# Turning gathered expert rows by DMA instead of TensorE, from the third pair of tiles on

## The chip, the cores and the metric

The kernel runs on one core of a Trainium2 chip. The time is device microseconds of one execution; the kernel before was timed three times, 662.5, 662.75 and 664.67 us, so its median is 662.75 us. The profile is of one further execution, which took 664.2 us by the same clock.

## The reference, cut to what matters

One layer: cross-attention on a layer-normed `x`, added to `x`; then a feed-forward stage, added again. The change touches the routed experts of the second part. Each of the 2048 tokens (512 numbers) is sent to the best two of eight experts:

```python
logits = flat @ router_w.T
weights = jax.nn.softmax(logits, axis=-1)
top_w, top_idx = jax.lax.top_k(weights, TOPK)          # TOPK = 2 of 8
...
ge = jnp.einsum('nh,eih->nei', xb, wg)                 # bf16, 512 -> 352
ue = jnp.einsum('nh,eih->nei', xb, wu)                 # bf16, 512 -> 352
he = jax.nn.sigmoid(ge) * ue
de = jnp.einsum('nei,ehi->neh', he, wd)                # bf16, 352 -> 512
routed = (comb.astype(jnp.bfloat16)[:, :, None] * de).astype(jnp.float32).sum(axis=1)
return x + shared_out.reshape(Bs, Ss, Hs) + routed.reshape(Bs, Ss, Hs)
```

A shared expert (`shared_out`) is computed for every token as well.

## The kernel before, in words

The attention part comes first and takes most of the span. Then the tokens are routed: a slot is worked out for each token and expert, and the normed rows are stored to memory as bf16 (`scr_yr`). The slots fill 39 tiles of 128 rows (`NTILE`), each tile of one expert alone. The tiles are worked in pairs: pair j holds tiles 2j and 2j+1 (a = 0 and 1), there are 20 pairs (`NP`), and the last has one tile.

There is no scheduler. Every step is put into its engine's queue with a number, `pe.at(tb + j + .4 * a, mm)` and the like, and each queue is emitted in the order of those numbers; a pair is one unit. A pair goes through these steps:

- **Gather** (`gather_slots`, L1697, POOL). One indirect DMA for each tile fetches its 128 rows of 1 KB from `scr_yr` into `XS[j % 4]`. Two of the four buffers lie in the tensor named CT in the trace, two in SW. From pair 4 on it waits until pair j-4 has been turned out of its buffer. In the queue it stands at `tb + j - 3.1`, some three pairs ahead of use.
- **Turn** (`turn_slots`, L1720, PE; its evacuation L1736, ACT). Eight 128x128 transposes against `identb` write PSUM bank 6, and one copy of 128x1024 brings them to `XT[j % 2]` (in CT). Pair 0 has a form of its own (L1712).
- **Gate and up** (`gate_up`, L1762, PE): eight matmuls of 352 columns for each tile, with the turned rows as stationary operand and the expert's weights picked by a register. L1758 loads the next eight expert offsets at every fourth pair.
- **Tanh** (L1774, ACT) and **hidden** (L1784, DVE).
- **Turn hidden** (L1800, PE) and its evacuation (L1811, ACT).
- **Down** (`down`, L1825, PE): three matmuls of 512 columns; evacuation L1838 (DVE) into `YS[j % 4]`; then **place** (L1845, POOL), an indirect DMA that scatters the tile's rows into `scr_ys`.

At four places (`BETWEEN`, behind pairs 3, 7, 11 and 15) nine matmuls of the shared expert (`shared_down`, L1575) stand between the pairs. When all tiles are placed, SP reads the rows back (`fetch_rows`, L1872), ACT seeds banks with them (`seed`, L1883) or DVE adds them, the remaining shared-expert blocks are summed and the output is stored. SP has nothing else in its queue between the stores of the normed rows (L1627) and `fetch_rows`.

Of the kernel before, what the change touches and what calls it, by code (L numbers as in the profile page):

```python
# [18 lines left out]
NTILE = 39  # L19
# [9 lines left out]
NP = 20  # L29
# [3 lines left out]
NK = 55  # L33
IT = 1 / 8
WHOLE = 2
WARM = (3, 1)
SPLIT = ((-0.08, 0.19), (0.01, 0.39), (0.05, 0.43), (0.24, 0.31), (0.35, 0.4))

# [29 lines left out]
def xattn_moe(nc, x, ctx, mask, maskc, wqkv, bqk, bv, sg, su, sd, we, out):  # L68
# [10 lines left out]
    with stack:  # L79
# [3 lines left out]
        def sem(name):  # L83
            return stack.enter_context(nc.semaphore(name))
# [129 lines left out]
        XS = [v[:, 1024 * i:1024 * i + 1024].rearrange("p (a n) -> p a n", a=2) for v in (cf, free) for i in range(2)]  # L214
        XT = [cf[:, 2048 + 1024 * i:3072 + 1024 * i].rearrange("p (k n) -> p k n", k=4) for i in range(2)]
# [29 lines left out]
        s_ys = [sem(f"ys{i}") for i in range(4)]  # L245
        s_yr = [sem(f"yr{i}") for i in range(2)]
        s_xs = [sem(f"xs{i}") for i in range(4)]
        s_g = [sem(f"gth{i}") for i in range(len(LOADS))]
        row_load = {(c, i): n for n, (c, a, b) in enumerate(LOADS) for i in range(a, b)}
        pe, act, dve, pool, sp = (Queue() for _ in range(5))  # L250
# [932 lines left out]
        last = [("D", blk, nt) for blk in range(4) for nt in range(4)]  # L1183
# [9 lines left out]
        nb = len(BETWEEN)  # L1193
# [5 lines left out]
        tb = base + len(seq) * dt_ + 2  # L1199
# [350 lines left out]
        def shared_down(blk, nt):  # L1550
            item = ("D", blk, nt)
            seeded = last.index(item) >= LATE
            r = dq[item]
            bank = bank_of[item]

            def mm(e):
                if nt == 0:
                    e.wait_ge(s["h"], hq["G", blk, 1] + 1)
                    e.wait_ge(s["h"], hq["G", blk, 0] + 1)
                if item == last[nb]:  # L1560
                    e.wait_ge(s["xte"], NP)
                elif item == last[nb + 1]:
                    e.wait_ge(s["hte"], NTILE)
                elif item in last[nb + 2:nb + 4]:
                    e.wait_ge(s["de2"], NTILE - 1 + last.index(item) - nb - 2)
                if seeded:
                    e.wait_ge(s["gw"], last.index(item) - LATE + 1)
                else:
                    wait_bank(e, item)
                n = slice(128 * nt, 128 * nt + 128)  # L1570
                for it in range(3):
                    h = pair16(HS2[0:96, H2[blk], :] if it == 2 else
                               HS[:, blk, it, :] if blk < 2 else E[:, 1, 2 * (blk - 2) + it, :])
                    for a, c in ((0, 0), (0, 1), (1, 0)):
                        ins = e.matmul(PS[:, bank, :], h[:, a, n], sdw[0:IW[it], c, it, :],  # L1575
                                       start=(it == a == c == 0 and not seeded), stop=(it == 2 and a == 1))
                ins.then_inc(s["dn"], 1)
            pe.at(when(item), mm)

            def open_bank(e):  # L1580
                wait_bank(e, item)
                e.matmul(PS[:, bank, :], sdw[0:1, 0, 0, 0:128], sdw[0:1, 0, 0, :], start=True, stop=False).then_inc(s["go"], 1)
            if seeded:
                pe.at(when(last[last.index(item) - 1]) - .01, open_bank)

            def evac(e):
                e.wait_ge(s["dn"], r + 1)
                i = 4 * blk + nt
                if i >= LATE:
                    e.wait_ge(s["ga"], 1 + adds.index((i, 0)))  # L1590
                else:
                    e.wait_ge(s["ba"], i + 1)
                acc = X[:, i, :]
                e.scalar_tensor_tensor(acc, PS[:, bank, :], ZO, acc, ALU.mult, ALU.add).then_inc(s["de"], 1)
            i = last.index(item)
            dve.at(tb + BETWEEN[i] + 1.84 if i < nb else sum_at("sum", i), evac)
# [88 lines left out]
        def gather_slots(j):  # L1685
            def f(e):
                if j == 0:
                    e.wait_ge(s["de"], listed)
                    e.wait_ge(s_yr[0], 32)
                    e.wait_ge(s_yr[1], 32)  # L1690
                if j == 2:
                    e.wait_ge(s["gu"], len(gi))
                if j >= 4:
                    e.wait_ge(s["xt"], j - 3)
                for a in range(min(2, NTILE - 2 * j)):
                    q = 2 * j + a
                    e.indirect_dma_start(XS[j % 4][:, a, :], None, yr,  # L1697
                                         bass.IndirectOffsetOnAxis(ap=IX[:, q:q + 1], axis=0))\
                        .then_inc(s_xs[j % 4] if q else s["xsa"], 16)
            pool.at(tb + j - 3.1 if j > 1 else when(("G", 3, 0)) + (.9 + .005 * j) * dt_, f)  # L1700

        def turn_slots(j):
            bank, spare = PS[:, 6, :].bitcast(BF), PS[:, 7, :].bitcast(BF)

            def mm(e):
                if j == 0:
                    e.wait_ge(s["de"], listed)
                    e.wait_ge(s["id"], 6)
                    for a in range(2):
                        e.wait_ge(s_xs[0] if a else s["xsa"], 16)  # L1710
                        for k in range(4):
                            ins = e.transpose((spare if a else bank)[:, 256 * k + 128 * a:256 * k + 128 * a + 128],  # L1712
                                              XS[0][:, a, 128 * k:128 * k + 128], identb[:, :])
                        ins.then_inc(s["xt"] if a else s["xt0"], 1)
                    return
                e.wait_ge(s_xs[j % 4], 32 * (j // 4) + 16 * min(2, NTILE - 2 * j) - (0 if j % 4 else 16))
                e.wait_ge(s["xte"], j)
                for k in range(4):
                    for a in range(2):
                        ins = e.transpose(bank[:, 256 * k + 128 * a:256 * k + 128 * a + 128],  # L1720
                                          XS[j % 4][:, a, 128 * k:128 * k + 128], identb[:, :])
                ins.then_inc(s["xt"], 1)
            pe.at(tb + j - .65, mm)

            def evac(e):
                rows = bank.rearrange("p (k n) -> p k n", k=4)
                if j == 0:
                    e.wait_ge(s["xt0"], 1)
                    e.activation(XT[0][:, :, 0:128], rows[:, :, 0:128], ACT.Copy).then_inc(s["xte0"], 1)
                    e.wait_ge(s["xt"], 1)  # L1730
                    e.activation(XT[0][:, :, 128:256], spare.rearrange("p (k n) -> p k n", k=4)[:, :, 128:256], ACT.Copy).then_inc(s["xte"], 1)
                    return
                e.wait_ge(s["xt"], j + 1)
                if j >= 2:
                    e.wait_ge(s["g2"], 2 * (j - 1))
                e.activation(XT[j % 2], rows, ACT.Copy).then_inc(s["xte"], 1)  # L1736
            act.at(tb + j - .5 if j else when(("G", 3, 1)) + .6 * dt_, evac)

        def gate_up(j, a):
            q = 2 * j + a  # L1740

            def mm(e):
                if q == 0:
                    e.wait_ge(s["we"], 16 * NE)
                if q < 2:
                    e.wait_ge(s["hm"], max(hq[p] for p in hq if pair_of[p] == 2 * q) + 1)
                if q >= 2:
                    e.wait_ge(s["h2"], q - 1)
                if q == 0:
                    e.wait_ge(s["xte0"], 1)  # L1750
                elif q == 1:
                    e.wait_ge(s["xte"], 1)
                if a == 0:
                    if j:
                        e.wait_ge(s["xte"], j + 1)
                    if j and j % 4 == 0:
                        n = min(8, NTILE - q)
                        e.reg_load(regs[0:n], ET[0:1, q:q + n])  # L1758
                expert[q] = e.snap(regs[q % 8], min_val=0, max_val=7 * 4352)
                for c in range(2):  # L1760
                    for k in range(4):
                        ins = e.matmul(PS[:, 2 * a + c, 0:352], XT[j % 2][:, k, 128 * a:128 * a + 128],  # L1762
                                       big[:, bass.ds(expert[q] + (1408 * c + 352 * k), 352)],
                                       start=(k == 0), stop=(k == 3))
                ins.then_inc(s["g2"], 1)
# [217 lines left out]
```

## Time and profile before

| what | value |
|---|---|
| median of 3 timed runs | 662.75 us |
| profiled execution: its own time / its span | 664.2 us / 662.2 us |
| TensorE (PE) busy | 612.8 us, 93% of the span |
| VectorE (DVE) busy | 510.8 us, 77% |
| ScalarE (ACT) busy | 472.6 us, 71% |
| GpSimd (POOL) busy | 363.9 us, 55% |
| mean granted TensorE clock | 0.987 of full speed |
| hardware DMA queue / software DMA queue | 33.8% / 11.8% of 16 engines |

The shares are means over stages with different limits. The experts' stage runs from about 525 to 633 us of the span. In the rows below a start is in us from the span's start, L is a line of the kernel before, PE is TensorE's matmuls, POOL's indirect DMAs count as busy for the time in which GpSimd makes them, and SPq is SP's DMA issue. What stands in brackets behind a row is the idle time of that engine just before it and what ended it.

### The profile page before, as it was taken

What the parts mean: (1) busy time and instruction counts of PE and PEld (TensorE: products, weight loads), DVE (VectorE), ACT (ScalarE), POOL (GpSimd) and SP (SyncE); (2) the same over time, 40 slices, a digit from 0 to 9 for tenths busy, and PEclk for the clock granted to TensorE, in tenths of its full rate; (3) what the DMA queues carried; (4) which work ended last, traced back from release to release, by engine and by line L of the source; (5) the groups of instructions that cost most, each with busy time, mean ns of one, the idle gap of its engine ahead of it and who ended that gap; (6) DMA issues with size and microseconds to landing.
All of it is one profiled execution on the core that took longest, in us unless ns stands there. A gap on an engine that the chain in (4) does not pass through costs nothing.

```text
span 662.2 us, 12534 instructions
## 1 busy us (share of the span) xinstructions
PE 612.8 (93%) x4082; PEld 262.1 (40%) x4082; DVE 510.8 (77%) x982; ACT 472.6 (71%) x662; POOL 363.9 (55%) x497
## 2 busy tenths in 40 slices
PE   4799999999999999999999999889799899999998
PEld 4543333333333333333333322134454366666533
DVE  2479899999999999999999999952727735454477
ACT  3654899899899899899898879983432266667512
POOL 5459453684684684684675354051832587777510
PEclk9899999999999999999999999999999989999989
DMA  8542424535535436454343351143895333333277
GB/s 294 183 136 68 118 93 153 154 116 159 144 98 186 133 112 190 116 165 136 87 144 109 88 150 51 51 91 103 196 224 110 78 94 104 100 102 100 84 236 295
DMA packets 64990, 88.66 MB, mean 134 GB/s; under 512 B 12624, under 2 KB 45264, under 8 KB 63904
## 3 DMA queue, kind: packets, MB, share of 16 engines
q1 hardware_dynamic: 60032, 68.72, 33.8%
q0 software_dynamic: 4896, 19.14, 11.8%
q8 instruction: 35, 0.57, 0.3%
q14 instruction: 27, 0.22, 0.1%
HBM read 63.75 MB, written 32.74 MB: 146 GB/s over the span
## 4 chain that ended last, share of the span: by engine, by line
PE 70%; DVE 10%; issue 7%; ACT 5%; DMA 4%; POOL 4%; SPq 1%; POOLq 0%; ACTq 0%
PE PS L1080 17%; PE PS L983 11%; PE PS L1052 8%; PE PS L1762 7%; DVE MX L993 7%; PE PS L842 5%; PE PS L1575 4%; PE PS L1825 4%; PE PS L1303 3%; ACT E L1066 2%; PE PS L837 2%; PE PS L988 1%; PE PS L930 1%; PE PS L1720 1%; PE PS L1259 1%
## 5 line engine op out<-in xcount | busy, mean ns | idle before, releaser
L993 DVE TENSOR_REDUCE MX<-PS 128x1 f32<-128x512 f32 x512 | 323.2, 684 | 17.2 <-PE PS L983 15.3
L1066 ACT ACTIVATE E<-PS 128x1024 f32<-128x1024 f32 x256 | 253.6, 1021 | 32.5 <-PE PS L1052 28.5
L983 PE MATMUL PS<-BIG 53*128 53x512 f16 x512 | 128.6, 384 | 12.1 <-DVE MX L993 10.7
L1080 PE MATMUL PS<-E,BIG 128*32 128x512 f32 x1024 | 136.4, 605 | 2.0 <-ACT E L1066 2.0
L1052 PE MATMUL PS<-BIG 55*128 55x512 f16 x512 | 101.2, 381 | 8.2 <-ACT E L1066 3.5
L876 POOL TENSOR_TENSOR ML<-BIG,ML 128x512 f32<-128x512 f32 x30 | 38.3, 1276 | 102.8 <-ACT BIG L852 102.6
L983 PEld LDWEIGHTS PS<-BIG 53*128 53x128 f16 x512 | 34.3, 93 | 133.9 <-DVE MX L993 120.2
L1784 DVE SCALAR_TENSOR_TENSOR E<-WP,PS 128x352 bf16<-128x352 f32 x39 | 20.3, 522 | 51.6 <-ACT WP L1774 50.6
L852 ACT ACTIVATE BIG<-PS,BIG 128x256 f32<-128x256 f32 x64 | 35.8, 561 | 27.6 <-PE PS L837 16.1
L1762 PE MATMUL PS<-BIG,CT 128*128 x312 | 54.1, 317 | 0.6 <-issue 0.4
L1052 PEld LDWEIGHTS PS<-BIG 55*128 55x128 f16 x512 | 26.3, 94 | 49.1 <-ACT E L1066 19.4
L842 PE MATMUL PS<-BIG,TB 128*128 128x256 f16 x288 | 39.7, 274 | 0.3
L1811 ACT ACTIVATE XN<-PS 128x384 bf16<-128x384 bf16 x39 | 19.1, 491 | 26.8 <-PE PS L1800 25.7
L879 POOL TENSOR_TENSOR WP<-ML,WP 128x512 f16<-128x512 f32 x30 | 34.8, 1158 | 2.4
L1080 PEld LDWEIGHTS PS<-E,BIG 128*32 128x32 f32 x1024 | 20.2, 108 | 37.6 <-issue 28.0
L1762 PEld LDWEIGHTS PS<-BIG,CT 128*128 128x128 bf16 x312 | 29.4, 99 | 13.5 <-issue 1.1
L842 PEld LDWEIGHTS PS<-BIG,TB 128*128 128x128 f16 x288 | 24.3, 98 | 20.7 <-ACT E L1066 10.7
L1303 PE MATMUL PS<-BIG,SW 128*128 128x512 f16 (+2 forms) x144 | 32.1, 380 | 0.4 <-DVE WP L1338 0.4
L878 POOL TENSOR_TENSOR WP<-ML,zero 128x512 f16<-128x512 f32 x30 | 31.2, 1039 | 2.4
L1825 PE MATMUL PS<-BIG,XN 128*128 x117 | 31.6, 379 | 0.7 <-ACT XN L1811 0.7
L1143 POOL TENSOR_TENSOR ML<-ML 128x512 f32<-128x512 f32 x16 | 20.4, 1278 | 20.7 <-DMA ML<-scr_recs 20.7
L1303 PE MATMUL PS<-E,SW 128*128 128x512 f16 (+2 forms) x144 | 31.8, 379 | 0.0
(262 smaller groups left out, 936.9 us busy)
## 6 DMA issues: line engine op xcount, KB each, us to landing
scr_parts<-WP SPq DMA_DIRECT2D x96, 128.0 KB
BIG<-scr_parts SPq DMA_DIRECT2D x64, 192.0 KB
BIG<-in_we POOLq DMA_DIRECT2D x8, 1088.0 KB, 13.5
scr_u<-ML SPq DMA_DIRECT2D x32, 256.0 KB, 3.0
X<-in_x SPq DMA_DIRECT2D x8, 512.0 KB, 6.6
CT<-in_ctx SPq DMA_DIRECT2D x8, 512.0 KB, 4.1
ML<-scr_u SPq DMA_DIRECT2D x16, 256.0 KB
ML<-scr_recs SPq DMA_DIRECT2D x16, 256.0 KB
```

What stands on the lines that cost most here:

```text
L842: ins = e.matmul(PS[:, slot(name), 0:256], WH[:, i, a, kt, 128 * o:128 * o + 128], src[:, r, kt, cols], start=(kt == a == r == 0), stop=(k ...
L852: e.activation(FB[:, i, cols], PS[:, slot(name), 0:256], ACT.Identity, bias=COL[:, b % 2, 4 * i + 2 + o:4 * i + 3 + o], scale=COL[:, b % 2 ...
L876: e.tensor_tensor(t1, FB[:, i, :], MB[:, b % 2, :], ALU.mult).then_inc(fr, 1)
L879: e.tensor_tensor(PT[:, i, 1, :], t1, PT[:, i, 0, :], ALU.subtract).then_inc(pt, 1)
L983: e.matmul(PS[:, yi[name] % 3, :], QK[rows, qb(u), 0, j0 + jj, 128 * tt:128 * tt + 128], QK[rows, qb(u), 1, j0 + jj, :], start=True, stop= ...
L993: e.tensor_reduce(MX[:, g % 2, c:c + 1], PS[:, yi[name] % 3, :], AX.X, ALU.max)\
L1052: ins = e.matmul(PS[:, slot(name) + a, :], QK[rows, qb(u), 1, j0 + jj, 128 * st:128 * st + 128], QK[rows, qb(u), 0, j0 + jj, :], start=Tru ...
L1066: e.activation(E[:, st, 2 * jj:2 * jj + 2, :], PS[:, slot(name):slot(name) + 2, :], ACT.Exp, scale=1 / 1024).then_inc(s["rc"], 1)
L1080: ins = e.matmul(PS[32 * hh:32 * hh + 32, AVB, :], VT[:, b % 2, st, 4 * (g % 4) + hh, :], E[:, st, hh, :], start=(st == 0), stop=(st == 3))
L1303: ins = e.matmul(PS[0:wide, pair + c, :], wt[:, a, k, 128 * it:128 * it + wide], yT[blk][:, r, k, :], start=(k == 0 and a == r == 0), stop ...
L1762: ins = e.matmul(PS[:, 2 * a + c, 0:352], XT[j % 2][:, k, 128 * a:128 * a + 128], big[:, bass.ds(expert[q] + (1408 * c + 352 * k), 352)], ...
L1825: ins = e.matmul(PS[:, 4 + a, :], HT[j % 2][:, it, 128 * a:128 * a + 128], big[:, bass.ds(expert[r] + (2816 + 512 * it), 512)], start=(it ...
```

## The change

Pairs 0 and 1 stay as they are (`BY_PE = 2`). For every later pair `turn_slots` puts nothing on PE and ACT; instead SP issues one `dma_start_transpose` for each tile, from `XS[j % 4]` straight to `XT[j % 2]`. It waits until both gathered tiles of the pair have landed, and until the gate-and-up matmuls of tile q-4, which read the same half of `XT`, are done. `gate_up` of each tile waits for that tile's own transpose (`s_xt`, one semaphore for each half of each `XT` buffer). From pair 6 on, `gather_slots` waits for the two transposes of pair j-4 instead of the PE turn. One wait of `shared_down` on the turn's evacuations goes.

```diff
+BY_PE = 2
...
+        s_xt = [sem(f"turned{i}") for i in range(4)]
...
-                if item == last[nb]:
-                    e.wait_ge(s["xte"], NP)
-                elif item == last[nb + 1]:
+                if item == last[nb + 1]:
...
                 if j >= 4:
-                    e.wait_ge(s["xt"], j - 3)
+                    if j - 4 < BY_PE:
+                        e.wait_ge(s["xt"], j - 3)
+                    else:
+                        for a in range(2):
+                            e.wait_ge(s_xt[2 * (j % 2) + a], 16 * ((j - 4 - BY_PE) // 2 + 1))
...
+        def turn_by_dma(j, a):
+            q = 2 * j + a
+
+            def f(e):
+                e.wait_ge(s_xs[j % 4], 32 * (j // 4) + 16 * min(2, NTILE - 2 * j) - (0 if j % 4 else 16))
+                if q >= 4:
+                    e.wait_ge(s["g2"], q - 3)
+                e.dma_start_transpose(XT[j % 2][:, :, 128 * a:128 * a + 128], XS[j % 4][:, a, :])\
+                    .then_inc(s_xt[2 * (j % 2) + a], 16)
+            sp.at(tb + j - .7 + .2 * a, f)
+
         def turn_slots(j):
+            if j >= BY_PE:
+                for a in range(min(2, NTILE - 2 * j)):
+                    turn_by_dma(j, a)
+                return
...
-                if j >= 2:
-                    e.wait_ge(s["g2"], 2 * (j - 1))
...
+                if j >= BY_PE:
+                    e.wait_ge(s_xt[2 * (j % 2) + a], 16 * ((j - BY_PE) // 2 + 1))
                 if a == 0:
-                    if j:
+                    if 0 < j < BY_PE:
                         e.wait_ge(s["xte"], j + 1)
```

How the order moves is seen at two places. On ACT, from the first tile's tanh on, the queue before reads as follows (`CT<-PS` is the evacuation of a turned pair, `XN<-PS` that of the turned hidden tiles, `WP<-PS` the tanh, `X<-X,TB` a piece of the base sum):

```order
L1774 ACTIVATE WP<-PS 128x352
L1736 ACTIVATE CT<-PS 128x1024
L1774 ACTIVATE WP<-PS 128x352
L1811 ACTIVATE XN<-PS 128x3x128 x2
L1774 ACTIVATE WP<-PS 128x352
L1736 ACTIVATE CT<-PS 128x1024
L1604 ACTIVATE X<-X,TB 128x512
```

The same stretch of ACT's queue of the changed kernel:

```order
L1793 ACTIVATE WP<-PS 128x352
L1753 ACTIVATE CT<-PS 128x1024
L1793 ACTIVATE WP<-PS 128x352
L1830 ACTIVATE XN<-PS 128x3x128 x2
L1793 ACTIVATE WP<-PS 128x352
L1604 ACTIVATE X<-X,TB 128x512
```

The second `CT<-PS` is gone, and so is every later one; pair 1 keeps its own. On SP, around the end of the stores of the normed rows, the queue before goes straight from them to the reading back of the experts' results:

```order
L1627 DMA scr_yr<-ML 128x4x512
L1627 DMA scr_yr<-E 128x4x512
L1872 DMA BIG<-scr_ys 128x512 x4
L1872 DMA BIG<-scr_ys 128x2x512 x10
L1872 DMA BIG<-scr_ys 128x4x512 x2
```

In the changed kernel 35 transposes stand between them, one for each tile from pair 2 on:

```order
L1627 DMA scr_yr<-ML 128x4x512
L1627 DMA scr_yr<-E 128x4x512
L1713 DMA_TRANSPOSE CT<-SW 128x4x128 x4
L1713 DMA_TRANSPOSE CT<-CT 128x4x128 x4
...
L1713 DMA_TRANSPOSE CT<-SW 128x4x128 x3
L1891 DMA BIG<-scr_ys 128x512 x4
L1891 DMA BIG<-scr_ys 128x2x512 x10
L1891 DMA BIG<-scr_ys 128x4x512 x2
```

On PE the eight transposes of each of the 18 later pairs are gone from between `down` and `gate_up`, and nothing else moved there. POOL's queue has the same instructions in the same order as before.

## Rows read from the trace of the kernel before

**Rows 1.** One stretch: length, busy PE, PEld, DVE, ACT, POOL, clock, DMA share, GB/s.
```profile
584.00:597.00 13.00, 13.00 (x100) 8.14 (x98) 6.36 (x11) 7.83 (x15) 9.94 (x11) 1.00 0.31 103
```
**Rows 2.** Chain of waits, 600 to 625 us: start, us, what.
```profile
601.38 0.45 PE PS L1720 x8
...
605.85 0.45 PE PS L1720 x8
...
613.21 1.95 PE PS L1575 x9
```
**Rows 3.** Timeline of POOL: pair 2's second gather, then from pair 17 to the end.
```profile
533.97 0.94 POOL L1697 DMA_INDIRECT SW<-scr_yr,IX  x1 [0.30 <-issue]
...
603.34 0.98 POOL L1697 DMA_INDIRECT CT<-scr_yr,IX  x1 [0.30 <-issue]
...
608.49 0.98 POOL L1697 DMA_INDIRECT SW<-scr_yr,IX  x1 [0.30 <-issue]
609.78 0.96 POOL L1697 DMA_INDIRECT SW<-scr_yr,IX  x1 [0.30 <-issue]
...
613.64 0.98 POOL L1697 DMA_INDIRECT SW<-scr_yr,IX  x1 [0.30 <-issue]
...
616.22 0.97 POOL L1845 DMA_INDIRECT scr_ys<-SW,bvB  x1 [0.30 <-issue]
617.49 0.97 POOL L1845 DMA_INDIRECT scr_ys<-SW,bvB  x1 [0.30 <-issue]
619.00 0.97 POOL L1845 DMA_INDIRECT scr_ys<-XN,bvB  x1 [0.53 <-DVE XN L1838]
...
630.47 0.97 POOL L1845 DMA_INDIRECT scr_ys<-SW,bvB  x1 [0.30 <-issue]
```
**Rows 4.** Timeline of PE: gate and up of tiles 4, 36 and 38.
```profile
539.19 1.36 PE L1762 MATMUL PS<-BIG,CT 128*128 x8
...
619.62 1.36 PE L1762 MATMUL PS<-BIG,CT 128*128 x8
...
624.09 1.36 PE L1762 MATMUL PS<-BIG,CT 128*128 x8
```
**Rows 5.** Chain of waits, from the last scatter on.
```profile
630.47 2.41 DMA scr_ys<-SW,bvB
...
635.24 3.02 DMA BIG<-scr_ys
638.28 0.70 ACT PS L1883
```
**Rows 6.** DMA issues of the whole execution: KB each, median us from issue to landing.
```profile
scr_u<-ML SPq DMA_DIRECT2D x32, 256.0 KB, 3.0
...
BIG<-scr_ys SPq DMA_DIRECT2D x10, 256.0 KB, 5.5
...
BIG<-scr_ys SPq DMA_DIRECT2D x4, 128.0 KB, 2.1
CT<-scr_yr,IX POOLq DMA_INDIRECT x20, 2.8
```
**Rows 7.** The page's DMA queues: packets, MB, share of 16 engines over the span.
```profile
q1 hardware_dynamic: 60032, 68.72, 33.8%
```
**Rows 8.** The same columns, DMA view of 528 to 662 us alone.
```profile
q0 software_dynamic: 3696, 10.10, 23.9%
```
**Rows 9.** Stretches behind the stage, columns as in rows 1.
```profile
638.00:640.00 2.00, 0.88 (x4) 0.43 (x5) 2.00 (x4) 1.30 (x2) 0.00 (x0) 0.91 0.87 260
640.00:642.00 2.00, 2.00 (x6) 0.65 (x5) 2.00 (x4) 0.00 (x0) 0.00 (x0) 0.50 0.98 321
642.00:644.00 2.00, 2.00 (x8) 0.52 (x7) 2.00 (x4) 0.69 (x1) 0.00 (x0) 0.74 1.06 335
```
**Rows 10.** The turn's PE transposes by operand buffer, with their duration min/median/max in ns.
```profile
L1720 PE MATMUL PS<-identb,SW x80: 219/219/229, 536.7 to 622.0; 128*128 128x128 bf16 x80
L1720 PE MATMUL PS<-identb,CT x72: 219/219/311, 532.1 to 611.2; 128*128 128x128 bf16 x72
```

## The prediction

> **What bounds the kernel now.** The page's shares say that TensorE is 93% busy, but they are means, so the stage of the edit comes first. The view of one stretch inside it [rows 1] shows PE busy for all 13.00 us at full clock, POOL for 9.94, ACT for 7.83, DVE for 6.36, and the DMA engines at a share of 0.31. Next the chain of waits gives PE's beat: from one turn to the next is 605.85 - 601.38 = 4.47 us for a pair, of which the turn is 0.45, so 4.02 without it; each fourth pair carries 1.95 us of shared-expert matmuls more [rows 2]. On average a pair costs PE 4.47 + 1.95 / 4 = 4.96 us now, and would cost 4.51.
>
> Then POOL, read in its timeline and not by its share. Each indirect DMA takes about 0.97 us there and 0.30 go by before the next. A pair needs four of them, two gathers and two scatters: 608.49 - 603.34 = 5.15 us [rows 3]. POOL is thus slower for a pair than PE already. It is hidden because its gathers are queued some three pairs ahead; in the course of the stage PE eats that lead up. Only after its last gather, at 613.64, does POOL begin to wait for results: 0.53 us before the scatter at 619.00 [rows 3].
>
> From the last scatter the end hangs in a chain: it is made at 630.47 and lands in 2.41 us, SP reads the rows back, the fetch that matters is issued at 635.24 and lands in 3.02, and ACT seeds the first bank at 638.28 [rows 5]. Whatever moves the last scatter moves the end.
>
> **What goes, step by step.** Rows 10 count 80 + 72 = 152 transposes, eight each for pairs 1 to 19. 18 of these 19 pairs lose them: 18 x 0.45 = 8.1 us of PE [rows 2], though a single one lasts 219 ns [rows 10], as they overlap. All of it lies on PE's path. ACT loses 18 copies; it has over 5 of 13 us free in the stretch [rows 1], so this I cost at nothing. What covers it is PE itself, and ACT only gets faster.
>
> Were PE alone the limit, the gate-up of tile 36 (pair 18) would start 17 turns earlier, 619.62 - 7.65 = 611.97, and that of tile 38 18 turns earlier, 624.09 - 8.1 = 616.0 [rows 4]. But pair 18's second gather is made at 609.78 [rows 3] and takes 2.8 us to land [rows 6]: 612.58. So PE would arrive before the rows are even there. The saving cannot be had in full.
>
> **What comes.** Let T be the time from the landing of a pair's rows until PE may use the first turned tile: SP's wake-up, its issue, the transfer, the semaphore. Then
> - tile 36 starts no earlier than 612.58 + T;
> - tile 38 no earlier than 613.64 + 2.8 + T = 616.44 + T [rows 3, 6], nor than 4.02 after tile 36: 616.60 + T, which is the later one.
>
> From tile 38's gate-up to the last scatter are 630.47 - 624.09 = 6.38 us [rows 3, 4]; I keep these. By this side the last scatter comes at 622.98 + T, and the gain is 7.49 - T.
>
> POOL has a limit of its own. Behind its last gather stand ten scatters. The third is made at 617.49, 1.27 us after the second [rows 3]; seven more without a wait end at 617.49 + 7 x 1.27 = 626.38. Against 630.47 that is a gain of 4.09 and no more. POOL's queue before that point has the same instructions in the same order and is already full, so it starts nothing earlier. The two sides meet at T = 3.4: below it POOL decides, above it each us of T costs one us.
>
> No row shows T. Nearest from below: SP's plain 128 KB reads land in 2.1 us [rows 6], the same bytes in the same queue. Nearest from above: 256 KB reads that take 5.5 us among other traffic [rows 6]; what the pieces may cost beyond that is a rival below. Between them 256 KB out of SBUF land in 3.0 us [rows 6]. I take **T = 3.0**: also a move out of SBUF issued by SP, and its double bytes stand for a transposition's finer pieces. So POOL decides, with 0.4 us to spare.
>
> Edits that cost nothing, and why. SP: nothing stands between the stores of the normed rows and the reading back, so no DMA queues behind the transposes' waits until the stage is over; the reading back waits for all scatters anyway. The wait for tile q-4: with gate-ups about 2 us apart it is met some 6 us ahead. POOL's new wait, for the two transposes of pair j-4: they must land before PE uses that pair, nearly four pairs before; behind it stand all later gathers and scatters, so it would cost at once if T came near 15 us. First use, pair 2: its second gather at 533.97 lands at 536.8, plus 3.0 is 539.8, where PE would come at 539.19 - 0.45 = 538.7 [rows 3, 4]: a PE wait of 1.1 us, but POOL's queue does not wait for it, and PE has some 0.64 us to a pair (5.15 - 4.51) in hand to make up for it. What is late next: POOL, on every pair.
>
> **The sum.** 18 turns, -8.1; given back as waits for POOL's gathers and in the tail, +4.0; net -4.1. Everything behind the last scatter moves with it: PE's own tail by 4.49, so it stays ahead. The profiled execution, 664.2 us, becomes 660.1. It was 1.45 above the median of the timed runs, 662.75; against that the forecast is **658.7 us**, 0.6% faster. A difference under 0.3%, 2 us, could not be told from none.
>
> **Rivals.**
> - *Latency decides* (T over 3.4). For it: gathers and scatters share the 16 engines with the transposes, and reads have taken 5.5 us [rows 6]. Against: the share is only 0.31 [rows 1]. At T = 5.5 the gain is 2.0, 660.8 us; at 7.5 none, 662.75; it crosses -0.3% at T = 5.5.
> - *The clock falls in the new waits.* PE will idle up to 5.15 - 4.02 = 1.1 us in a pair. In 638 to 640, idle for 1.1 us, the granted clock fell to 0.91, then stood at 0.50 and 0.74 in the next two stretches of 2 us [rows 9]: (0.09 + 0.50 + 0.26) x 2 = 1.7 us of work lost. A pair then costs 4.02 + 1.7 = 5.7, over POOL's 5.15 by 0.55. PE would come 0.6 + T = 3.6 us early at pair 18 and gains 0.64 a pair on POOL, so it meets the limit some six pairs before: 6 x 0.55 = 3.3 lost, 662.0 us. Against it: the pairs with shared matmuls have no such wait.
> - *The DMA engines become the bound*, and the kernel slower. A packet of SP's queue holds an engine for 0.338 x 16 x 662.2 us / 60032 = 60 ns on average [rows 7]. If each of a tile's 512 block rows of 128 elements is one packet, a transposition takes 512 x 60 ns / 16 = 1.9 us of all engines. An indirect DMA takes 0.239 x 16 x 134 us / 77 / 16 = 0.42 (77, from 10.10 MB in pieces of 128 KB) [rows 8], a tile two of them: 2.74 us for each tile in all. 35 tiles from 536.8 on end at 632.7, when tile 38 may start instead of at 624.09: 8.6 later, 671.4 us. It decides from (624.09 - 536.8) / 35 - 0.83 = 1.66 us for a transposition. Against it: 1.9 is an average over far larger packets; for it: the pieces on the writing side can be smaller still.
>
> The Trainium skill ("VectorE: DVE Perf Modes", the three transpose paths) puts a 128x128 bf16 transpose at 390 ns on TensorE and 1309 ns on the DMA crossbar, and advises TensorE where the result may land in PSUM. Estimated from that page, four blocks one behind the other would take 5.24 us for a tile, and 35 tiles 183 us, some 96 us later than now: about 759 us. Its figure for TensorE is above this trace's 219 ns, of which eight together take 0.45 us [rows 2, 10]; of the crossbar no row here tells.
>
> **How the numbers follow.** Forecast (POOL decides, 658.7): 0.5. Latency decides: 0.2, half of it with over 2 us left. The clock: 0.1, mostly within 2 us of before. DMA engines, or a T beyond 9.5: 0.2. Faster 0.5 + 0.1 + 0.03 = 0.63; same 0.1 + 0.07 = 0.17; slower 0.2. The range starts 1 us under the forecast, since POOL's end allows no more, and runs to 668, which takes in latency, clock and the mild part of the DMA case; outside are most of the 0.2 of that case and little at the low end. The likeliest case alone: 657.7 to 660.5.
>
> **What would show it.** In the profile after: POOL's indirect DMAs back to back, 1.27 to 1.29 us apart, up to the last scatter at about 626.4; PE with waits of up to 1.1 us before gate-ups of the late pairs, released by a DMA into CT; the transposes landing within about 3 us. It is wrong if POOL waits between gathers (the transposes hold its buffers), if landings grow from pair to pair (engines full), if PEclk falls inside the stage, or if PE still has no waits.

## The result, and the profile after

The changed kernel takes 661.39 us (median of 22 runs, 658.59 to 666.05), the kernel before beside it 664.85 (22 runs, 660.77 to 669.16). The ratio is 0.9956, 95% interval 0.9939 to 0.9973: 0.44% or 2.9 us faster (by the two medians 3.5). The forecast was 0.6%, 4.1 us. The direction held, the size did not, and the way in which the gain is limited was taken from the wrong side.

The profiled execution of the changed kernel took 664.16 us with a span of 662.3, which is 2.8 us above its own median. It must be read with that in mind; two further profiles of the same kernel follow under the experiments. On its page, the busy line and the two queues (packets, MB, share of 16 engines) read:

```profile
PE 606.1 (92%) x3938; PEld 255.0 (39%) x3938; DVE 510.6 (77%) x982; ACT 456.8 (69%) x644; POOL 364.4 (55%) x497
...
q1 hardware_dynamic: 79072, 73.31, 37.6%
q0 software_dynamic: 4896, 19.14, 12.6%
```

PE and ACT do less, as the edit says (612.8 and 472.6 before). SP's queue has 79072 packets where it had 60032 [rows 7]: the transpositions came to 19040 packets.

The same stretch as in [rows 1], and three shorter ones inside it or behind it, same columns:

```profile
584.00:597.00 13.00, 9.59 (x43) 4.90 (x42) 4.37 (x8) 3.72 (x8) 9.92 (x11) 0.74 0.72 153
586.00:590.00 4.00, 0.76 (x3) 0.50 (x4) 0.67 (x2) 0.35 (x1) 3.08 (x4) 0.78 0.77 188
590.00:594.00 4.00, 4.00 (x16) 1.94 (x14) 1.00 (x2) 1.54 (x3) 3.09 (x4) 0.50 0.65 144
594.00:598.00 4.00, 4.00 (x20) 1.97 (x19) 1.24 (x3) 0.46 (x1) 2.99 (x4) 0.87 0.65 164
```

PE, busy for all 13.00 us before, now has gaps; POOL is as busy as it was (9.94 and 9.92); the share of the DMA engines went from 0.31 to 0.72. After an idle stretch in 586 to 590 PE stood at half clock in 590 to 594. The chain of waits says what it waited for there (start, us, what):

```profile
577.59 0.98 POOL CT L1701
578.57 0.31 issue
578.88 3.71 DMA CT<-scr_yr,IX
582.59 0.02 issue
582.60 5.34 DMA CT<-CT
587.95 1.29 issue
589.24 2.52 PE PS L1781 x8
```

This is pair 12. Its second gather is issued at 578.88 and lands 3.71 us later, SP issues the transposition in the same instant, that lands after 5.34, and then PE still needs 1.29 before the gate-up: most of it is the load of the next eight expert offsets, which stands behind the wait for the turned tile and takes 0.99 us here, from 588.1 on. From the gather to the gate-up 589.24 - 578.88 = 10.36 us go by, where the prediction had reckoned 2.8 + 3.0. POOL's timeline shows the ends of the stage, and PE's the gate-ups of tiles 4, 22 and 24 with the waits before them:

```profile
525.36 1.08 POOL L1701 DMA_INDIRECT CT<-scr_yr,IX  x1 [0.17 <-issue]
...
613.68 0.99 POOL L1701 DMA_INDIRECT SW<-scr_yr,IX  x1 [0.30 <-issue]
...
630.95 0.97 POOL L1864 DMA_INDIRECT scr_ys<-SW,bvB  x1 [0.30 <-issue]
```

```profile
540.30 1.36 PE L1781 MATMUL PS<-BIG,CT 128*128 x8 [1.54 <-DMA CT<-SW]
...
581.64 1.37 PE L1781 MATMUL PS<-BIG,CT 128*128 x8 [1.11 <-DMA CT<-SW]
...
589.24 2.52 PE L1781 MATMUL PS<-BIG,CT 128*128 x8 [3.41 <-issue]
```

The last gather is made as early as before, 613.68 against 613.64 [rows 3], but the last scatter at 630.95 instead of 630.47. In this one execution the stage from the first gather to the last scatter, which I use as the sharper measure below, is 105.59 us long, against 630.47 - 525.39 = 105.08 before. Waits and half clock ate the whole saving here. The landings, in the DMA view of 528 to 662 us (median us at the end):

```profile
SW<-scr_yr,IX POOLq DMA_INDIRECT x19, 3.5
CT<-SW SPq DMA_TRANSPOSE x19, 3.1
...
CT<-CT SPq DMA_TRANSPOSE x16, 3.4
```

### The profile page after: what moved, and what is told of

Same layout as the page of the kernel before. It is cut to its first block, busy times and chain, and to the rows that moved or that the text cites. A ratio compares the mean times of both kernels' runs of the same rounds, so it can differ in the third digit from the quotient of the medians.

```text
span 662.3 us, 12293 instructions
## 1 busy us (share of the span) xinstructions
PE 606.1 (92%) x3938; PEld 255.0 (39%) x3938; DVE 510.6 (77%) x982; ACT 456.8 (69%) x644; POOL 364.4 (55%) x497
## 3 DMA queue, kind: packets, MB, share of 16 engines
q1 hardware_dynamic: 79072, 73.31, 37.6%
## 4 chain that ended last, share of the span: by engine, by line
PE 63%; DVE 11%; issue 8%; POOL 6%; DMA 6%; ACT 5%; SPq 1%; POOLq 0%; ACTq 0%
PE PS L1082 17%; PE PS L985 11%; PE PS L1054 8%; DVE MX L995 7%; PE PS L844 5%; PE PS L1781 5%; PE PS L1575 3%; PE PS L1305 3%; ACT E L1068 2%; PE PS L1844 2%; PE PS L839 2%; PE PS L990 1%; PE PS L932 1%; POOL scr_ys L1864 1%; POOL E L1362 1%
## 5 line engine op out<-in xcount | busy, mean ns | idle before, releaser
L1781 PE MATMUL PS<-BIG,CT 128*128 x312 | 56.1, 325 | 6.4 <-issue 3.7
L1781 PEld LDWEIGHTS PS<-BIG,CT 128*128 128x128 bf16 x312 | 30.9, 101 | 24.9 <-issue 7.9
L1844 PE MATMUL PS<-BIG,XN 128*128 x117 | 32.3, 386 | 0.7 <-ACT XN L1830 0.7
L1305 PE MATMUL PS<-BIG,SW 128*128 128x512 f16 (+2 forms) x144 | 32.1, 380 | 0.4 <-DVE WP L1340 0.4
```

The costliest lines, as they stand in the source:

```text
L1305: ins = e.matmul(PS[0:wide, pair + c, :], wt[:, a, k, 128 * it:128 * it + wide], yT[blk][:, r, k, :], start=(k == 0 and a == r == 0), stop ...
L1844: ins = e.matmul(PS[:, 4 + a, :], HT[j % 2][:, it, 128 * a:128 * a + 128], big[:, bass.ds(expert[r] + (2816 + 512 * it), 512)], start=(it ...
```

## The experiments

Three theories, lettered as in the expectations below. A: POOL's indirect DMAs alone decide (floor 626.38 - 525.39 = 101.0 us for the stage). B: the way from gather to turned tile decides; the changed kernel misses the floor because that way takes longer than the 5.8 us taken. C: a rare long wait of PE, with the clock at half behind it, is what costs. Further rivals: the DMA engines are full; PE's load of offsets costs; POOL was never a limit. What the runs bear out in the end is B, with A's floor beneath it. All runs are in this table; "tail" is the span less the last scatter, and the lengths are of one profiled execution each. Timed runs of one version spread over some 4 us to either side, so ratios are good to 0.2 to 0.45%.

| kernel | first gather | last scatter | stage | tail | ratio to before, 95% |
|---|---|---|---|---|---|
| before | 525.39 | 630.47 | 105.08 | 31.7 | 1 |
| changed | 525.36 | 630.95 | 105.59 | 31.4 | 0.9956 [0.9939, 0.9973] |
| e1_again | 525.00 | 628.84 | 103.84 | 30.6 | 0.9985 [0.9951, 1.0019] |
| e9_again | 525.08 | 628.33 | 103.25 | 31.1 | 0.9956 [0.9925, 0.9987] |
| e2_no_turn | 528.18 | 629.22 | 101.04 | 32.1 | 0.9955 [0.9937, 0.9973] |
| e3_relief_before | 525.21 | 630.38 | 105.17 | 32.0 | 0.9989 [0.9965, 1.0013] |
| e4_relief_after | 525.94 | 625.59 | 99.65 | 31.5 | 0.9902 [0.9869, 0.9935] |
| e5_own_rows | 526.27 | 627.90 | 101.63 | 32.4 | 0.9947 [0.9918, 0.9976] |
| e6_early | 525.21 | 626.15 | 100.94 | 32.9 | 0.9898 [0.9853, 0.9944] |
| e11_early | 525.36 | 626.49 | 101.13 | 33.7 | 0.9936 [0.9904, 0.9968] |
| e7_early_before | | | | | 0.9996 [0.9963, 1.003] |
| e8_best | 524.00 | 624.95 | 100.95 | 32.3 | 0.995 [0.9918, 0.9983] |
| e12_best | 525.29 | 626.22 | 100.93 | 33.7 | 0.9942 [0.9913, 0.9971] |
| e10_load_first | 527.86 | 631.04 | 103.18 | 32.0 | 0.9949 [0.9919, 0.9979] |

**The changed kernel again**, without an edit, twice.

> The changed kernel once more, for a second profile and a ratio. Theory A (POOL's queue decides): last scatter made at about 626.4 us of the span, ratio 0.994. Theory B (the way from gather to turned tile decides): PE has waits for DMA before the gate-ups of pairs 12 to 18, last scatter at 627 to 629, ratio 0.995 to 0.997. Theory C (one long PE wait in mid-stage and the fall of the clock behind it, as in the profile after): now and then a wait of 3 us with the clock at 0.5 behind it, last scatter at 629 to 631, and the profile differs from the one seen by some us.

> The changed kernel once more, as the measure beside which the next three stand. Ratio to before between 0.9940 and 0.9985 (so far 0.9956 and 0.9985). First gather to last scatter 103 to 106 us; in the late pairs PE waits of 1 to 3.4 us released by a DMA into CT. If its stage were at 101 us with no long wait, the latency would not be its limit on every execution.

Both profiles have a span of 659.4 us, 2.8 under that of before. That is near the gain of the first series and of e9_again (0.9956 each), so these are the ones to read. In e1_again's own series the gain did not show: the median was 664.92 us, the ratio 0.9985 with 1 inside its interval, and its profile is 3.7 us under its median. The chain of waits of e9_again at pair 18 and POOL's timeline from there:

```profile
609.47 4.62 DMA SW<-scr_yr,IX
614.09 0.02 issue
614.10 3.58 DMA CT<-SW
617.68 0.24 issue
617.92 1.36 PE PS L1781 x8
```

```profile
613.33 0.98 POOL L1701 DMA_INDIRECT SW<-scr_yr,IX  x1 [0.30 <-issue]
...
619.74 0.97 POOL L1864 DMA_INDIRECT scr_ys<-XN,bvB  x1 [0.30 <-issue]
621.77 0.97 POOL L1864 DMA_INDIRECT scr_ys<-XN,bvB  x1 [1.06 <-DVE XN L1857]
623.23 0.97 POOL L1864 DMA_INDIRECT scr_ys<-XN,bvB  x1 [0.49 <-DVE XN L1857]
625.79 0.97 POOL L1864 DMA_INDIRECT scr_ys<-SW,bvB  x1 [1.59 <-DVE SW L1857]
...
628.33 0.97 POOL L1864 DMA_INDIRECT scr_ys<-SW,bvB  x1 [0.30 <-issue]
```

Two halves are to be seen. Up to 619.74 POOL works back to back, as predicted. Then three scatters wait for results; beyond the usual 0.30 that is 0.76 + 0.19 + 1.29 = 2.24 us, and 101.0 + 2.24 is the 103.25 of the table. The results are late because pair 18's gate-up is: 4.62 + 3.58 + 0.25 = 8.45 us behind its second gather. From there all goes by the prediction's own numbers: tile 38's gate-up at 621.95 is 4.03 later, and the last scatter 6.38 after that. e1_again has the same picture, with 618.43 - 609.39 = 9.04 us on that way:

```profile
609.39 4.83 DMA SW<-scr_yr,IX
614.22 0.02 issue
614.23 3.95 DMA CT<-SW
618.19 0.24 issue
618.43 1.36 PE PS L1781 x8
```

**No transposition at all.** This separates the transfer from POOL's floor.

```diff
-                        for a in range(2):
-                            e.wait_ge(s_xt[2 * (j % 2) + a], 16 * ((j - 4 - BY_PE) // 2 + 1))
+                        e.wait_ge(s_xs[j % 4], 32 * ((j - 4) // 4) + 32 - (0 if j % 4 else 16))
...
-                for a in range(min(2, NTILE - 2 * j)):
-                    turn_by_dma(j, a)
...
-                    e.wait_ge(s_xt[2 * (j % 2) + a], 16 * ((j - BY_PE) // 2 + 1))
+                    e.wait_ge(s_xs[j % 4], 32 * (j // 4) + 16 * min(2, NTILE - 2 * j) - (0 if j % 4 else 16))
```

> The changed kernel without any turn from pair 2 on: PE waits for the landed rows and multiplies what pair 0 and 1 left in the buffers (the rows' turning is left out). A: POOL's last scatter stays at about 626.4, ratio 0.994, like the changed kernel. B: the wait gets shorter by the whole transpose, so it is 2 to 3 us faster than the changed kernel, up to POOL's end at 626.4. C: no long wait and no fall of the clock; last scatter at 626 to 627, ratio 0.993 to 0.994, with less spread than the changed kernel.

The stage takes 101.04 us. With the transfer gone altogether it ends at the floor that was worked out from [rows 3], and no earlier, so POOL is a limit. The ratio, 0.9955, cannot be told from the changed kernel's 0.9956: what the stage gained, 2 us and more, its tail gave back in part, 32.1 us where the changed kernel has 30.6 to 31.4. PE has a wait here too, in its timeline:

```profile
606.44 1.36 PE L1778 MATMUL PS<-BIG,CT 128*128 x8 [2.13 <-issue]
```

This is pair 16. By the chain of waits its rows landed at 604.99, 1.45 us before; in that time the load of offsets stands. PE is now there before the rows, and neither part of the wait cost anything, as POOL did not wait.

**POOL relieved**, in the kernel before and in the changed one: from pair 2 on SP fetches the second tile's rows by a plain read of the same size.

```diff
-                for a in range(min(2, NTILE - 2 * j)):
+                for a in range(min(1 if j > 1 else 2, NTILE - 2 * j)):
...
+            def plain(e):
+                free(e)
+                r = 128 * (j % 16)
+                e.dma_start(XS[j % 4][:, 1, :], yr[r:r + 128, :]).then_inc(s_xp[j % 4], 16)
...
+                sp.at(tb + j - 3.1, plain)
```

> The kernel before, with the odd tile's gather of pairs 2 to 18 taken from POOL and made by SP as a plain 128 KB read of rows that are not the routed ones (the choice of those rows is left out). POOL has three DMAs a pair, 3.9 us, in place of 5.15. Every theory takes PE to pace the kernel before at the end of the stage: last scatter at 630 to 630.5, ratio 0.998 to 1.001. If POOL paced it already, it gets faster by 2 us or more.

> The changed kernel with the same relief of POOL. A: with POOL out of the way PE's 8.1 us come through, last scatter at about 622.5, ratio 0.988. B: the way from gather to turned tile is the same length but starts earlier, so most of it comes through too, last scatter at 623 to 624; no gain over the changed kernel would speak against both. C: no waits on gathers, so no fall of the clock, ratio 0.988.

Before, the relief is worth nothing (105.17): PE sets the beat. In the changed kernel it takes the stage to 99.65, below the floor of a fully loaded POOL; the same relief that did nothing before gives 105.59 or some 103.5 less 99.65 here, so the limit has moved from PE to POOL's side. The run does not part POOL's count of DMAs from the way to the turned tile, as half of the rows now come by a plain read. Over PE's own floor, 105.08 - 8.1 = 96.98, 2.67 us are left. PE's timeline shows new waits before the gate-ups of tiles 4, 6 and 8, together 2.23 us, and the first gate-up comes 5.01 us behind the first gather instead of 4.47, 0.54 more, which makes 2.77 in all:

```profile
540.18 1.36 PE L1799 MATMUL PS<-BIG,CT 128*128 x8 [0.33 <-DVE E L1821]
...
545.61 1.41 PE L1799 MATMUL PS<-BIG,CT 128*128 x8 [1.24 <-DMA CT<-SW]
...
550.50 1.36 PE L1799 MATMUL PS<-BIG,CT 128*128 x8 [0.66 <-DVE E L1821]
```

**The way to the turned tile made shorter**: each gathered tile has a semaphore of its own, so that the first tile's transposition does not wait for the second tile's rows.

```diff
-                        .then_inc(s_xs[j % 4] if q else s["xsa"], 16)
+                        .then_inc(s_xp[j % 4] if j >= BY_PE and a == 0 else s_xs[j % 4] if q else s["xsa"], 16)
...
-                e.wait_ge(s_xs[j % 4], 32 * (j // 4) + 16 * min(2, NTILE - 2 * j) - (0 if j % 4 else 16))
+                if a == 0:
+                    e.wait_ge(s_xp[j % 4], 16 * ((j - 2) // 4 + 1))
+                else:
+                    e.wait_ge(s_xs[j % 4], (16, 32, 16, 16)[j % 4] + 16 * (j // 4))
```

> The changed kernel with a semaphore of its own for each gathered tile, so that SP turns a pair's first tile 1.3 us before its second has been fetched. Theory B (the way from gather to turned tile decides; in the last pair but one it took 9.0 us in the second look, in place of the 5.8 forecast): the way gets about 1.3 us shorter, last scatter 1 us earlier than in the changed kernel, ratio to before 0.995 to 0.997. Theory C (rare long waits with the fall of the clock): no difference to the changed kernel beyond its spread.

101.63 us: one POOL wait of 0.90 before the third-last scatter, 0.60 over the usual 0.30, is all that is left. The work is the same, so neither the DMA engines nor the number of transpositions holds the changed kernel back. POOL's timeline:

```profile
625.35 0.97 POOL L1868 DMA_INDIRECT scr_ys<-SW,bvB  x1 [0.90 <-DVE SW L1861]
```

**The way begun earlier**: from pair 4 on the gathers stand one pair further ahead in POOL's queue. Twice in the changed kernel, once in the kernel before.

```diff
-            pool.at(tb + j - 3.1 if j > 1 else when(("G", 3, 0)) + (.9 + .005 * j) * dt_, f)
+            pool.at(tb + j - (4.1 if j > 3 else 3.1) if j > 1 else when(("G", 3, 0)) + (.9 + .005 * j) * dt_, f)
```

> The changed kernel with the gathers from pair 4 on put one pair earlier into POOL's queue; nothing else moves. B: the way stays as long but starts 5.15 us earlier, so PE meets it no more at the end: from the first gather to the last scatter 101.0 to 101.5 us, POOL's indirect DMAs without a wait, ratio 0.993 to 0.995. C: as the changed kernel, 103 to 106 us.

> The kernel before with the same earlier gathers. B and C: PE paces it and its gathers have some 4 us in hand, so nothing changes: 105 us from the first gather to the last scatter, ratio 0.998 to 1.002. If it gets faster too, the earlier gathers and not the turn by DMA are the gain.

> The changed kernel with gathers one pair earlier, once more. POOL's limit reached: first gather to last scatter 101.0 us (floor), last scatter some 4 us earlier than before, ratio 0.988 to 0.995. Were the earlier 0.9898 luck, the ratio is that of the changed kernel beside it.

100.94 and 101.13: the floor. POOL waits nowhere in e6_early and once in e11_early, 0.17 us over its usual 0.30. In the kernel before the same edit gives nothing (0.9996; its profiled execution took 673.95 us, 9.5 above its median, so it has no row in lengths, but even there the stage, at a granted clock of 1.00, is 104.94 us long). So it is the late start of the way in the changed kernel, and not early gathers as such, that is worth 2 to 3 us. The ratio 0.9898 of e6_early, from six runs, did not come again: 0.9936, whose interval overlaps that of the changed kernel beside it. Timeline of POOL in e11_early:

```profile
623.94 0.97 POOL L1864 DMA_INDIRECT scr_ys<-SW,bvB  x1 [0.47 <-DVE SW L1857]
...
626.49 0.97 POOL L1864 DMA_INDIRECT scr_ys<-SW,bvB  x1 [0.30 <-issue]
```

In this profile the span does not follow the stage in full: 3.95 us were won there, but 660.2 against 662.2 is 2.0, as the tail took 2.0 back. (The timed runs give 3.5 us by the medians, 660.91 against 664.44, and 4.2 by the ratio.) In these stretches behind the stage, columns as in [rows 1], the clock stood at half for 6 us, where the shares of [rows 9] come to (0.09 + 0.50 + 0.26) x 2 / 0.5 = 3.4:

```profile
634.00:636.00 2.00, 0.55 (x3) 0.32 (x4) 2.00 (x4) 1.30 (x2) 0.00 (x0) 1.00 0.93 279
636.00:638.00 2.00, 2.00 (x7) 0.72 (x5) 1.91 (x4) 0.00 (x0) 0.00 (x0) 0.50 1.02 312
638.00:640.00 2.00, 2.00 (x6) 0.41 (x5) 2.00 (x4) 0.42 (x1) 0.00 (x0) 0.50 1.06 355
640.00:642.00 2.00, 2.00 (x7) 0.66 (x5) 2.00 (x4) 0.27 (x1) 0.00 (x0) 0.50 0.99 320
```

**The load of offsets ahead of the wait**, alone, and **all three edits together**.

```diff
+                if a == 0 and j and j % 4 == 0:
+                    n = min(8, NTILE - q)
+                    e.reg_load(regs[0:n], ET[0:1, q:q + n])
...
-                    if j and j % 4 == 0:
-                        n = min(8, NTILE - q)
-                        e.reg_load(regs[0:n], ET[0:1, q:q + n])
```

> Changed kernel with PE's load of the expert offsets put ahead of its wait for the turned tile, nothing else. If the exposed load costs its length: at pairs 4, 8, 12 and 16 up to 1.3 us less on PE each where PE waits there, some 1 to 2 us less of the stage than in the changed kernel (102 to 104 us), ratio 0.3% lower at most. If the transposition's way alone is the limit: the wait before those pairs' gate-up is released by a DMA and is longer by what the load took before, the stage is as in the changed kernel, no difference.

> The changed kernel with earlier gathers, a semaphore for each gathered tile, and the load of the next eight expert offsets put ahead of the wait for the turned tile. B: POOL's floor, 101.0 us from the first gather to the last scatter, ratio 0.993 to 0.994, no more than the earlier gathers alone at the end of the stage, but less spread. C: the same 101 us only in executions without a long wait.

> Earlier gathers, own semaphore for each row tile, and the offsets' load ahead of the wait, once more. The same floor of POOL: stage 101.0 us; ratio within 0.3% of the kernel with earlier gathers alone, as POOL is the limit of both and nothing that PE saves behind it counts.

The load alone changes nothing: 103.18 us against 103.25. PE's wait at pair 16, which has such a load, is 0.58 us in e10_load_first and 0.50 in e9_again, so it did not get shorter. The stage again ends behind pair 18, which has no load, and there the way from the second gather takes 620.62 - 612.28 = 8.34 us, as in the other two profiles:

```profile
612.28 4.63 DMA SW<-scr_yr,IX
...
616.93 3.46 DMA CT<-SW
...
620.62 1.36 PE PS L1781 x8
```

The combination stands at the floor (100.95 and 100.93), as the earlier gathers alone do, though its PE waits are shorter. By the ratios no order among the last versions can be told; in the last series, taken side by side, the changed kernel stood at 0.9956, the early gathers at 0.9936, the combination at 0.9942, the load alone at 0.9949, each to some 0.3%. What the edits do is shown by the lengths of their stages, each from one or two executions, and not by the timed runs.

## Why the prediction was right or wrong

- **18 turns leave PE: right**, and POOL stands next behind PE, as foreseen. The floor of 101.0 us, which came from counting ten scatters behind the last gather, was met within 0.15 us by the five profiles in which nothing else stood in the way (e2, e6, e8, e11, e12: 100.93 to 101.13).
- **The failed step: the way from a pair's second gather to its turned tile, taken as 2.8 + T with T = 3.0.** At pair 18 it took 8.45 us (e9) and 9.04 (e1). The gather landed after 4.62 and 4.83, the transposition after 3.58 and 3.95, and some 0.25 went for the two wake-ups. So both terms were too small, the gather's by more. It had been read off the kernel before, where no transposition shared the DMA engines; there every gather that the trace places landed after 2.8, in e2 after 2.9. In e1 they took 2.8 to 4.8, and the few that it places in 595 to 613 us 4.3 in the median. The prediction's "POOL decides, with 0.4 us to spare" fell with this step: POOL waited for results.
- **The form was right, the branch wrong.** The rival on latency said 7.49 - T. Counted from the nominal 2.8, T is 8.45 - 2.8 = 5.65 and 9.04 - 2.8 = 6.24, which gives 1.84 and 1.25; the stage got shorter by 105.08 - 103.25 = 1.83 and 105.08 - 103.84 = 1.24. The 0.4 us between the two sides were too little to put half of the chance on one of them.
- **The base.** Of the 2.7 us by which 661.39 missed 658.7, 2.1 are the kernel before: its median of three runs was 662.75, that of 22 is 664.85. Three runs had come out low by chance; the other 0.6 are the gain as the medians have it.
- **Where the 2.8 us between the profiled spans come from.** In e9, 0.31 is an earlier start of the stage, 1.83 the stage, 0.66 the tail; in e1 0.39, 1.24 and 1.17. No edit stands ahead of the stage, so its start is chance: it lies between 524.00 and 528.18 in the table. The stage alone, 1.24 and 1.83, is under half of the 4.1 that was forecast for it; that the spans come nearer is luck. That the tail only moves along was wrong: before, the clock fell in it [rows 9], in these three profiles of the changed kernel it stayed at 1.00. Why is open, as is whether it is so in most runs.
- **Pair 2:** a wait of 1.1 us was foreseen; it was 1.54, 2.00 and 1.40. The same term, and without effect, since POOL's queue went on.
- **SP's edits cost nothing: not quite.** One issue of a transposition holds SP for 1.2 us, up to 2.47, so a pair's second one starts that much later. PE's load of offsets behind the new wait was overlooked; in the profile after it laid most of 1.29 us on the longest chain, but e10 shows that it is not what limits.
- **The clock:** this rival came true in one of three profiles of the changed kernel. Its pattern had been misread: the wait in [rows 9] was 1.59 us long, and 1.1 only the part inside 638 to 640. It came behind a wait of 3.41 us, not of the 1.1 forecast; PE then ran 4 us at half clock, and the gate-up of tile 36 came 620.55 - 617.92 = 2.6 us later than in e9, with the last scatter behind it. How often this happens stays open: a mean granted clock of 0.985 or less stands beside 14 of the 46 timed executions of the changed kernel, none of them under 664 us, but also beside 25 of 93 of the kernel before, and it does not tell where in the span the clock fell.
- **The DMA engines: refuted.** In 533 to 625 us the queue of the transpositions had this (packets, MB, share):

```profile
q1 hardware_dynamic: 19040, 4.59, 26.0%
```

  For 35 of them that is 544 packets and 0.131 MB each, and 0.26 x 92 / 35 = 0.68 us of all engines, where the rival had taken 1.9 and needed 1.66. The count of packets, 512, was nearly right; the price of 60 ns was an average over far larger ones, where 0.26 x 16 x 92 us / 19040 makes 20. Nor did landings grow from pair to pair: in e10 the gathers that the trace places took 4.5 us in the median in 545 to 560 us and 2.9 in 590 to 605.

The Trainium skill ("VectorE: DVE Perf Modes", the three transpose paths) gives 1309 ns for a 128x128 block on the DMA crossbar. Estimated from that page, four of them one behind the other would take 5.24 us a tile. In the profile after, 35 tiles went through between 536.7 and 618.0 us, one each 2.4, and one landed 3.1 to 3.4 us after its issue in the median, so the blocks do not queue in that manner. The skill also says that transposing DMAs on this chip are "as fast as regular DMAs" ("Advanced Engine Details and Errata", X-Bar Transpose (TRN2)). In time to landing these runs differ from that: the plain 128 KB reads behind the stage land in 2.2 us in the same profile, the transpositions of as many bytes a microsecond later, though beside other traffic.

## What to carry to other kernels

When work moves from a busy engine to a DMA, price the whole way from the producer's issue to the consumer's start in the traffic that the change itself makes, and compare it with the lead that the queue gives; if the lead is short, move the producer forward in its queue before making the transfer faster. Work out the next limit by counting instructions on the engine behind it (here POOL's indirect DMAs): that floor was met within 0.15 us. And judge such a change by the length of its stage in several profiles, since a gain under 1% drowns in the spread of the timed runs, some 4 us to either side here.

## What the runs showed of the hardware

A transposition of 128x512 bf16 holds SP for 1.19 us at least, and for up to 2.47. It lands after 2.7 to 4.2 us in the profile after, for the most part; the chain there also has one of 5.34. Gathers beside such transfers land later: lowest, median and highest are 2.7, 3.4 and 4.3 us in the profile after and 2.8, 3.0 and 4.8 in e1, against 2.8 throughout before and 2.9 in e2_no_turn, where the transpositions are left out. In 528 to 662 us the software queue of the gathers and scatters held the engines for 28.2% in the profile after, for the same 3696 packets and 10.10 MB that took 23.9% before [rows 8]; whether the engines or the queues make the landings late was not tried apart.

An idle PE does not lose its clock by the length of the wait alone. Behind the stage it idled 2.83 us in the profile after and stayed at full clock, and 1.59 us in the kernel before, where it then stood at half (PE's timelines of the changed kernel, then of before; the second row's longer time shows the clock):

```profile
640.83 1.46 PE L1575 MATMUL PS<-SW,E 128*128 128x512 f16 x6 [2.83 <-ACT PS L1902]
```

```profile
639.12 2.25 PE L1575 MATMUL PS<-SW,E 128*128 128x512 f16 x6 [1.59 <-ACT PS L1883]
```

What else decides it stays open.
